# LN normalisation reads the root as a broadcast tensor instead of a second per-partition scalar

**Profiler page.** How to read it: one execution, slowest core, us unless ns; L and a number is a source line. 1 busy time by engine, 2 the same in 40 slices (tenths; PEclk the granted TensorE clock), 3 DMA queues, 4 the chain that set the end, 5 groups by cost and what they waited for, 6 DMA issues and landing times.

```text
span 269.7 us, 5798 instructions
## 1 busy us (share of the span) xinstructions
PE 231.8 (86%) x2074; PEld 182.0 (67%) x2074; DVE 173.5 (64%) x493; ACT 107.8 (40%) x282; POOL 144.1 (53%) x163
## 2 busy tenths in 40 slices
PE   0668979959999899999999899989998976885845
PEld 0545757847877787868787778777776755565734
DVE  3365568486495859594959496859676857744420
ACT  2114424613445354625462537262716251351211
POOL 5232534634557575757484747474736665384330
PEclk9979999979999999999999999999999999899777
DMA  8960000000000000000000000000000000000000
GB/s 173 273 179 0 2 1 2 1 0 2 2 2 2 0 2 19 2 2 2 19 2 0 2 21 2 0 4 19 1 4 2 19 0 2 0 2 19 1 22 21
DMA packets 13221, 5.64 MB, mean 21 GB/s; under 512 B 6660, under 2 KB 12696, under 8 KB 13192
## 3 DMA queue, kind: packets, MB, share of 16 engines
q1 hardware_dynamic: 7952, 3.62, 5.3%
q10 hardware_dynamic: 5080, 1.18, 2.3%
q0 software_dynamic: 160, 0.46, 0.6%
HBM read 4.21 MB, written 1.05 MB: 19 GB/s over the span
## 4 chain that ended last, share of the span: by engine, by line
PE 50%; DVE 17%; issue 14%; POOL 12%; DMA 4%; ACTq 2%; ACT 1%; POOLq 0%; DVEq 0%
PE F L994 8%; PE F L1003 8%; PE SC L941 7%; POOL grs L527 5%; DVE nrm L620 5%; DMA xall<-in_L_attn_X 4%; PE F L1017 3%; PE F L1018 3%; PE SC L912 3%; DVE sc L679 2%; DVE rsin L663 2%; PE A L923 2%; PE A L957 2%; DVE rcos L657 2%; PE F L903 2%
## 5 line engine op out<-in xcount | busy, mean ns | idle before, releaser
L527 POOL TENSOR_TENSOR grs<-gve,half 128x16 f32<-128x16 f32 x16 | 46.5, 2907 | 13.9 <-DVE gve L686 13.9
L545 POOL TENSOR_TENSOR sc<-scraw,msk 128x512 f32<-128x512 f32 x16 | 20.4, 1273 | 34.2 <-ACT scraw L379 34.2
L1003 PE MATMUL F<-w,hT 128*128 128x128 f32 x256 | 36.2, 283 | 0.5 <-ACT hT L407 0.3
L994 PE MATMUL F<-y2T,w 128*128 128x256 f32 x128 | 35.2, 422 | 1.3 <-ACT y2T L397 1.3
L513 POOL TENSOR_TENSOR ve<-mv,eps 128x2 f32<-128x2 f32 x40 | 8.0, 199 | 51.2 <-DVE mv L614 51.2
L1003 PEld LDWEIGHTS F<-w,hT 128*128 128x128 f32 x256 | 32.6, 197 | 1.7 <-ACT hT L407 0.9
L679 DVE TENSOR_TENSOR sc<-SC,msk 128x512 f32<-128x512 f32 x48 | 31.3, 684 | 3.2 <-PE SC L941 2.4
L941 PE MATMUL SC<-qT,kT 32*128 32x128 f32 x512 | 30.8, 317 | 0.0
L516 POOL TENSOR_TENSOR rs<-ve,half 128x2 f32<-128x2 f32 x40 | 28.7, 718 | 3.2 <-POOL ve L513 0.2
L407 ACT ACTIVATE hT<-F,vcol 128x256 f32<-128x256 f32 x64 | 26.9, 473 | 6.5 <-PE F L994 6.2
L994 PEld LDWEIGHTS F<-y2T,w 128*128 128x128 f32 x128 | 25.2, 207 | 5.4 <-ACT y2T L397 1.8
(11 more groups left out here) (81 smaller groups left out, 429.4 us busy)
## 6 DMA issues: line engine op xcount, KB each, us to landing
w<-in_L_attn_ffn_w SPq DMA_DIRECT2D x4, 256.0 KB, 5.3
out<-xall SPq DMA_DIRECT2D x8, 128.0 KB, 1.8
xall<-in_L_attn_X ACTq DMA_DIRECT2D x1, 896.0 KB, 9.8
rot<-in_rotation SPq DMA_DIRECT2D x1, 512.0 KB, 6.1
msk<-in_masks SPq DMA_DIRECT2D x1, 197.0 KB, 3.2
qint<-in_L_ffn_w_gate POOLq DMA_DIRECT2D x1, 192.0 KB, 4.5
qint<-in_L_ffn_w_up POOLq DMA_DIRECT2D x1, 192.0 KB, 4.4
qint<-in_L_ffn_w_down SPq DMA_DIRECT2D x1, 192.0 KB, 4.3
```

The lines of the kernel that those rows point to most:

```text
L527: nc.gpsimd.tensor_tensor(grs[p][:, :], gve[p][:, :], half[:, :], ALU.pow).then_inc(grstd_ready[p], 1)
L994: m = mm(F[FFN_BANK[k]][:, r * S:(r + 1) * S], w1[s][:, f * P:(f + 1) * P], y2T[p][:, :], start=True, stop=True)
L1003: m = mm(F[1][:, t * P:(t + 1) * P], hT[p][:, f, t * P:(t + 1) * P], w2[s][:, f, :], start=(f == 0), stop=(f == NF - 1))
```

**Starting point.**

| | before |
|---|---|
| time, median of 3 runs | 272.16 us (272.0 to 274.24) |
| the profiled execution's own time | 271.48 us |
| its span, first to last instruction | 269.7 us |
| PE busy | 231.8 us, 86% |
| DVE busy | 173.5 us, 64% |
| POOL busy | 144.1 us, 53% |
| ACT busy | 107.8 us, 40% |
| chain that ended last, by engine | PE 50%, DVE 17%, issue 14%, POOL 12% |
| normalising line (DVE nrm L620) in that chain | 5% |

**Reference program.**

```python
def _layernorm(x, w, b):
    mu = x.mean(-1, keepdims=True)
    var = ((x - mu) ** 2).mean(-1, keepdims=True)
    return (x - mu) * jax.lax.rsqrt(var + EPS) * w + b
...
for i in range(L):
    Xn = _layernorm(X, ln1_w[i], ln1_b[i])
    # Q, K, V, decayed scores, group norm, gate G
    Y = G * Y @ WO[i] + X
    Yn = _layernorm(Y, ln2_w[i], ln2_b[i])
    X = jax.nn.silu(Yn @ ffn_w1[i] + ffn_b1[i]) @ ffn_w2[i] + ffn_b2[i] + Y
```

**Change tried.** The normalising instruction takes the mean as its per-partition scalar as before. The root is no longer a second per-partition scalar: it is a tensor input, one column broadcast over the 128 features with step zero. The instruction becomes a scalar_tensor_tensor. Order, waits and all other instructions stay.

```diff
             def ln_normalise(k, dst, src, j):
                 passed(dve, ln_rstd[k], j)
                 for t in range(T):
-                    b = nc.vector.tensor_scalar(dst[:, t, :], src(t), mv[k][:, t, 0:1], rs[k][:, t:t + 1],
-                                                ALU.subtract, ALU.mult)
+                    b = nc.vector.scalar_tensor_tensor(out=dst[:, t, :], in0=src(t), scalar=mv[k][:, t, 0:1],
+                                                       in1=rs[k][:, t:t + 1].broadcast_to([P, D]),
+                                                       op0=ALU.subtract, op1=ALU.mult)
                 b.then_inc(ln_done[k], 1)
```

**After the run.** Change in run time: +0.87%.

| | before | after |
|---|---|---|
| time, median of 12 runs | 270.17 us (268.61 to 274.58) | 272.87 us (271.61 to 273.81) |
| ratio, 95% interval | | 1.0087 (1.0057 to 1.0117) |
| span of the profiled execution | 269.7 us | 271.0 us |
| DVE busy | 173.5 us | 175.8 us |
| PE busy | 231.8 us | 231.8 us |

A forecast was written before the change was run, and what follows sets the result against it. TensorE was taken to bound the steady part, busy 27.30 of 28.00 us. The base 272.16 plus 0.7 gave 272.9 us, lowered to 272.6 for a possibly earlier DVE release, with a range of 267.0 to 274.4.

The forecast's parts named there:

- The wait stays: Normalising pairs beside GpSimd's qk: two SBUF inputs still contend with GpSimd, so the pair's wait (1.55 us before) remains.
- The price of a tile alone: Each normalising tile: some 355 ns against 333, 1.6 us for 40 pairs; under half on the path, so 0.7 us added.
- The release gives a few tenths back: Normalising pairs: a read releasing DVE slightly earlier may return a few tenths of a us, taking 272.9 to 272.6 us.
- The sum: Whole kernel: 272.16 + 0.7 = 272.9 us, stated as 272.6 after the possible few tenths back.
- The other side: Normalising pairs: no GpSimd exclusion, 0.7 instead of 1.55 us, time about 266.7 us; faster by over 1% had chance 0.22.

**Why the prediction was right, and what in it was off.**

**The outcome and its main cause.** The change makes the kernel 0.9% slower (270.17 to 272.87 us, ratio 1.0087, 1.0057 to 1.0117). The cause is that the new form waits for GpSimd as the old one did and, once released, streams its 128 elements at one a step, where the old form took two a step. GpSimd's rotation sum (its addition of 512 elements, qk<-rcos,rsin) keeps VectorE out until it ends; the second tile of a pair ended 0.08 us after it before and 0.14 us after it now. With 256 elements in that tile it was 0.28 us. At 1.04 ns a step (the unhindered tile of 256 elements took 472 ns, that of 128 took 339), 64, 128 and 256 steps are 0.07, 0.13 and 0.27 us: what follows the release is the streaming and hardly anything else.

This is on the path at the second normalisation of each layer, which meets the rotation sum: twice in a period of the steady part (two units of work), which went from 27.92 to 28.06 us. With only those normalisations changed the kernel had a ratio of 1.0079 (1.0046 to 1.0111) and the same 28.06 us; with only the others changed, 1.0012 (0.998 to 1.0045) and 27.93 us. With the tile that waits doubled, it had 1.0199 (1.0145 to 1.0253) and 28.34 us.

**The wait stays: right.** The forecast that a second SBUF input keeps GpSimd and VectorE apart as the double rate (two elements a step) did was the step that decided between "about the same" and "much faster". The kernel after has the wait in the same places: while GpSimd works from 149.21 to 150.53, the pair takes 1.62 us. The section "Who interferes with whom" of the page "SBUF — State Buffer" of the Trainium skill says that a VectorE instruction with two SBUF inputs contends with a GpSimd instruction that reads SBUF, and the trace agrees. The converse was shown too: the old tensor_scalar, with one SBUF input read in an order that takes its double rate away, ran in 0.71 us a pair straight through GpSimd's operation, and all 80 tiles took 393 to 408 ns. The Trainium skill, page "VectorE: DVE Perf Modes", section "Mode 2×_2P — use both read ports for one tensor", asks for an outermost dimension that is even, or odd and equal in source and destination. Here it was 63 against 126, and the tile took 64 ns more than the 333 of the double rate, in agreement.

**The price of a tile alone: mis-sized.** The forecast took 355 ns for the new form against 333, so 0.04 us for a pair and 1.6 us over 40 pairs. Alone it took 339 ns, and unhindered pairs went from 0.60 to 0.61 or 0.62 us. The forecast's 355 came from an instruction with one per-partition scalar, but it put no price on the second one that the old form had. An estimate of that price: at 1.04 ns a step the streaming of the old form is 67 ns and the rest 266; the new form streams for 133 ns and the rest is 206, so 60 ns less with one scalar less. A tensor_scalar without any per-partition scalar stands in the kernel before:

```profile
L753 DVE TENSOR_SCALAR qflt<-qint x3: 351/355/355, 9.0 to 9.5; 128x384 f32<-128x384 int32 x3
```

At two elements a step its streaming is 200 ns and the rest 155, so 111 ns less with two scalars less. Both point to 55 to 60 ns a scalar, which nearly pays for the lost rate. No run changed the number of scalars alone: the first pair differs in the instruction too, the second in the type of the input. The total busy time of DVE rose by 175.8 - 173.5 = 2.3 us, more than the 1.6 forecast, because almost all of it comes from the pairs that wait: 0.06 to 0.08 us each.

**"The release gives a few tenths back": wrong.** The forecast subtracted 0.3 us, on the thought that a mere read might free VectorE sooner. The distance from GpSimd's end to VectorE's end nearly doubled, from 0.08 to 0.14 us. This sign was the step that failed: in a tile that waits, the fixed part of the instruction is over when GpSimd ends and the streaming isn't, so it pays the 64 more steps in full and gets nothing for the scalar it saved.

**The sum.** Forecast were 0.7 us added, less the 0.3. From the ln2 pair (the second normalisation's) that starts at 63.93 us in the trace before to the one at 257.32 it took 193.39 us; from 64.86 to 259.52 after, 194.66 us: 1.27 us more. The runs say 2.35 us (1.5 to 3.2). The median after, 272.87 us, lies next to the forecast 272.6 partly by luck: the forecast began at 272.16 us, the median of three runs, where twelve gave 270.17. Against that base the forecast of +0.4 us was a fifth of what was measured, though both stay within 1%.

**The other side was underpriced.** The stated way to a faster kernel was that the new form doesn't exclude GpSimd, that TensorE's gap of 0.69 us closes in some eight places, and that the time ends at 266.7 us. The kernel whose normalisations have one SBUF input at one element a step showed no exclusion and had a ratio of 0.954 (0.948 to 0.960), with its two best runs at 256.91 and 258.13 us and the other two near 261.7. In the steady part it gave 0.82 us a period, not 0.69. In the profiled run the stretch between the same two ln2 pairs was 249.13 - 62.04 = 187.09 us, 6.3 us shorter than 193.39; the rest of the 269.7 - 260.0 = 9.7 us lies ahead of the first pair (63.93 - 62.04 = 1.9 us) and after the last (12.38 - 10.87 = 1.5 us). TensorE's granted clock differed as well: 0.974 in the mean in this profile, 0.987 in the two best runs, 0.962 in the profile before.

**What stays open.** Of the 1.27 us some 0.95 is the longer waits. The other 0.3 us lies between 217 and 236 us, where the granted clock dips in both kernels at different places (0.57 at 228 to 232 us before; 0.87 there and 0.70 at 232 to 236 us after). Early in the trace the dips differ too: 0.61 at 16 to 20 us and 0.73 and 0.85 in the two stretches from 56 to 64 us before, and 0.57 at 36 to 40 us, 0.61 and 0.53 from 56 to 64 us after. There twelve matmul passes took 2.87 instead of 1.55 us and four took 2.57 instead of 1.32. But the mean clock of both profiles is 0.962, and at the same mean clock the loss remains: ten runs of the kernel after with 0.962 took 272.97 us in the mean, ten later runs of the kernel before with 0.961 or 0.962 took 271.09, a difference of 1.9 us; at 0.967 and 0.968 it was 271.92 (two runs) against 269.62 (nine), 2.3 us. So more time at low clock explains at most some tenths of the 2.35 us. The time also moved by 13 to 17 times the change of the period in each of the four kernels that changed it (0.14 us here and with the second normalisations alone, 0.42 with the doubled tile, 0.82 the other way without exclusion), while only some seven periods lie between the first and the last ln2 pair that waits. The remainder therefore seems to go with the change and not with chance; where it arises wasn't shown.

**What to carry to other kernels.**

When an instruction's mean is twice its minimum, price the wait before the instruction. A VectorE form that reads one SBUF tensor at one element a step was slower alone (397 against 333 ns) and still shortened this kernel by 3 to 5%, because GpSimd works beside it, while the form that swaps the double rate for a second SBUF input kept the wait and streamed longer after it. What counts behind a wait is the streaming time left, not the cost of the instruction alone.

**What was not expected of the hardware.**

GpSimd does not keep VectorE out for the whole of every operation. Its power of 16 elements (grs<-gve,half) runs 2.90 us, and a VectorE pair that starts after it isn't held, neither in the old form nor in the new. Timeline of the kernel before, then of the kernel after:

```profile
137.37 2.90 POOL L527 TENSOR_TENSOR grs<-gve,half 128x16 f32<-128x16 f32 x1
137.50 0.60 DVE L620 TENSOR_SCALAR nrm<-lin,mv,rs 128x128 f32<-128x128 f32 x2
```

```profile
138.71 2.90 POOL L527 TENSOR_TENSOR grs<-gve,half 128x16 f32<-128x16 f32 x1
138.84 0.62 DVE L620 SCALAR_TENSOR_TENSOR nrm<-lin,mv,rs 128x128 f32<-128x128 f32 x2
```

The Trainium skill's page "SBUF — State Buffer" says in "Who interferes with whom" of VectorE at its double rate and GpSimd that whoever issues first gets the pair of ports that they share for the whole instruction and the other fully blocks. For the rotation sum of 512 elements the traces agree, for this power they don't, and the measurement decides: a long GpSimd operation with little data left VectorE alone. Why it did wasn't tested. The second surprise is how cheap the new form is by itself: 339 ns for 128 elements with one per-partition scalar. The tensor_scalar with two scalars and another order of reading took 397 for 126 elements at the same rate.
